# Expert tiles of a fused attention and MoE kernel: rows gathered in quarters and turned on VectorE

## The chip, the cores and the metric

One of the cores of a Trainium2 chip runs the whole program. The metric is the device time of one execution, in microseconds (us).

## The reference

Two layers are computed on T = 4096 rows of D = 512 (float32). Each is a layer norm, an attention s, a feed-forward g, and x + s * silu(g). The change touches the routed experts of the first layer's feed-forward, which are, cut to what matters:

```python
weights, selected_experts = top 6 of 32 experts per row (out of 2 of 4 groups), weights divided by their sum
xs = x_exp[sort_idx]                       # rows sorted by expert
g = ragged_dot(xs, w_gate, group_sizes)    # 512 -> 352
u = ragged_dot(xs, w_up, group_sizes)
d = ragged_dot(silu(g) * u, w_down, group_sizes)   # 352 -> 512
expert_out = sum over the 6 of d * weight
```

## The kernel before

The program runs in phases: phase_front (norm, projections, router), phase_attend, phase_experts, phase_mix, phase_last. Only phase_experts and a line of first_slots (in phase_attend) are touched.

**Tiles.** The pairs of row and expert are sorted into tiles of 128 slots; a tile belongs to one expert, and an expert has at least MINT = 4 tiles. With these inputs there are 208 tiles. The tables env.ids (row number of each slot), env.wslot (its weight) and env.first (first tile of each expert, and loop counts) are in SBUF. Slots that no row uses point to spare rows.

**One tile, in seven steps.** (1) POOL gathers its 128 rows of 2 KB from xn_d in HBM into xs, one of two buffers (`gather`, L1287), and when PE has used the tile before, copies xs to xg (`pass_on`, L1297). (2) PE turns xg by four transposes of 128x128 into psX (L1426). (3) ACT rounds psX to the upper half of xT (L1479), and DVE subtracts to get the lower half (L1528): each float32 product is made as three products of such halves (`mm3`, L106 to L108). (4) PE makes gate and up, 24 products of 352 columns into psG and psU. (5) ACT makes silu (sg, L1487), DVE the product h (L1536). (6) PE turns h into psH (`turn_h`, L1407), ACT and DVE split it (hT, L1468 and L1519), and PE makes the down product, 9 products of 512 columns into psY (`down`). (7) DVE copies psY to y (`out`, L1524), ACT scales it to yw (`weigh`, L1474), and POOL adds yw to acc_d in HBM by an indirect DMA (`add`, L1317).

**Order.** It is written out by hand. `experts` walks over the 32 experts, for each three written tiles and a hardware loop (Fori) over the others. In tile i an engine also does late parts of earlier tiles: PE does the transposes of i, down(i - 2), turn_h(i - 1), then gate and up of i. ACT does xT of i, hT of i - 1, yw of i - 2, then part(), then silu of i. part() is one third of the split of the next expert's weights into halves (L1459 and L1463 on ACT, L1511 and L1514 on DVE); only the first three tiles of an expert have it. The weights are loaded by SP, a third at a time, when xT_full says that PE has turned the tile.

**Buffers and queues.** xT, hT, y, yw, to (the row numbers of the scatter) and ws (the weights, one column) are single buffers. ACT may write yw again only when y_free says that the scatter before has landed, which POOL finds by waiting on y_out. POOL's loop in one turn does: wait that rows landed, wait for PE's transposes, copy xs to xg, gather the tile after next but one, wait for y_out and raise y_free, copy to, wait for yw, scatter, wait for yw again and copy ws (`weight`, L1306). All indirect DMAs, gathers and scatters, are issued by POOL, in its program's order. The semaphores of this phase start at CR = 3, so that `done(i)` is i + 4.

## Time and profile before

| | |
|---|---|
| median of 3 runs | 4164.4 us (4162.44 to 4164.52) |
| the profiled execution's own time | 4162.31 us |
| its span | 4160.5 us |
| PE busy | 3943.3 us, 95% of the span |
| DVE, ACT, POOL busy | 2128.3, 1653.8, 1404.1 us |
| DMA | 561.45 MB, mean 135 GB/s |

The span is the profiled execution from its first to its last instruction. An engine's busy time counts its rows; overlapping matmul rows count once. The granted clock of TensorE is given in tenths of full speed (2.4 GHz) or as a number from 0 to 1. The experts run from about 740 to 2185 us of the span. A row of an indirect DMA on POOL is the time in which POOL issues it, not the transfer.

### The profile page before, as it was taken

To read this page: it belongs to the slowest core of one execution; us is meant where nothing else is said; L and a number is where in the kernel's file an instruction comes from. 1 tells how busy PE (TensorE), PEld (TensorE's weight loads), DVE (VectorE), ACT (ScalarE), POOL (GpSimd) and SP (SyncE) were. 2 spreads that over 40 slices of the span, in tenths; PEclk is the share of its full clock that TensorE was granted. 3 is DMA by queue.
4 is the path that set the end of the run, shared out by engine and by line. 5 is a ranking of instruction groups with operands and counts; after the bars stand their busy time and mean duration, and the time that the engine had idled before them with its cause. 6 is when DMAs were issued, how large, how long until landed. Compare 5 with 4: busy or idle time off the path is not lost. (4 is left out here: it accounts for less than half of the span.)

```text
span 4160.5 us, 67726 instructions
## 1 busy us (share of the span) xinstructions
PE 3943.3 (95%) x22317; PEld 3414.9 (82%) x22318; DVE 2128.3 (51%) x4217; ACT 1653.8 (40%) x3268; POOL 1404.1 (34%) x2073
## 2 busy tenths in 40 slices
PE   8969988899999999999997999998999999999998
PEld 6757777799899999989985888886788888788887
DVE  7768887444444444444436556564433334334333
ACT  3357776344434444334333434333322222222222
POOL 0035555555555555555550344443000000000000
PEclk9989999899999999999998999999999999999999
DMA  9989875555555656556645545443333133132221
GB/s 337 340 207 205 180 151 110 132 125 126 122 117 126 131 126 132 119 117 134 144 73 188 170 161 185 147 155 109 96 107 104 59 102 113 53 102 79 84 86 43
DMA packets 352043, 561.45 MB, mean 135 GB/s; under 512 B 33217, under 2 KB 198753, under 8 KB 347618
## 3 DMA queue, kind: packets, MB, share of 16 engines
q1 hardware_dynamic: 282898, 394.19, 31.9%
q0 software_dynamic: 68944, 164.62, 18.4%
q8 instruction: 121, 1.98, 0.2%
q14 instruction: 80, 0.66, 0.1%
HBM read 384.36 MB, written 174.34 MB: 134 GB/s over the span
## 5 line engine op out<-in xcount | busy, mean ns | idle before, releaser
L2482 POOL DMA_DIRECT2D out<-d_res x32 | 17.3, 542 | 1253.7 <-DVE d_res L2718 1253.7
L1317 POOL DMA_INDIRECT acc_d<-e_yw,e_to x208 | 335.9, 1615 | 288.2 <-ACT e_yw L1474 271.7
L2664 DVE TENSOR_TENSOR d_h<-d_sg,d_psU 128x512 f32<-128x512 f32 x136 | 93.5, 687 | 508.8 <-PE d_psU L108 450.1
L1536 DVE TENSOR_TENSOR e_h<-e_sg,e_psU 128x352 f32<-128x352 f32 x208 | 108.2, 520 | 397.1 <-ACT e_sg L1487 397.0
L106 PE MATMUL e_psG<-e_gu,e_xT 128*128 128x352 f32 x832 | 289.3, 348 | 12.3 <-DVE e_xT L1528 12.0
L107 PE MATMUL e_psG<-e_gu,e_xT 128*128 128x352 f32 x832 | 272.2, 327 | 0.0
L108 PE MATMUL e_psG<-e_gu,e_xT 128*128 128x352 f32 x832 | 271.2, 326 | 0.0
L106 PE MATMUL e_psU<-e_gu,e_xT 128*128 128x352 f32 x832 | 270.7, 325 | 0.0
L107 PE MATMUL e_psU<-e_gu,e_xT 128*128 128x352 f32 x832 | 269.9, 324 | 0.0
L1287 POOL DMA_INDIRECT e_xs<-xn_d,e_idx x209 | 209.9, 1004 | 170.9 <-POOL e_idx L1284 166.6
L108 PE MATMUL e_psU<-e_gu,e_xT 128*128 128x352 f32 x832 | 266.5, 320 | 0.0
L106 PE MATMUL e_psY<-e_wd,e_hT 128*128 128x512 f32 (+1 forms) x624 | 263.0, 421 | 1.2 <-DVE e_hT L1519 1.2
L1487 ACT ACTIVATE e_sg<-e_psG 128x352 f32<-128x352 f32 x208 | 96.2, 463 | 418.4 <-PE e_psU L108 418.4
L2593 ACT ACTIVATE d_hT<-d_h 128x512 fp32r<-128x512 f32 x136 | 86.0, 632 | 438.8 <-DVE d_h L2664 380.8
L107 PE MATMUL e_psY<-e_wd,e_hT 128*128 128x512 f32 (+1 forms) x624 | 249.0, 399 | 0.0
L1468 ACT ACTIVATE e_hT<-e_psH 128x384 fp32r<-128x384 f32 x208 | 102.1, 491 | 368.7 <-PE e_psH L1407 368.7
L108 PE MATMUL e_psY<-e_wd,e_hT 128*128 128x512 f32 (+1 forms) x624 | 246.4, 395 | 0.0
L2586 ACT ACTIVATE d_sg<-d_psG 128x512 f32<-128x512 f32 x136 | 81.3, 598 | 413.0 <-PE d_psG L108 413.0
L106 PE MATMUL d_psY<-d_wd,d_hT 128*128 128x512 f32 x576 | 226.9, 394 | 6.5 <-DVE d_hT L2673 6.5
L107 PE MATMUL d_psY<-d_wd,d_hT 128*128 128x512 f32 x576 | 225.0, 391 | 0.0
L108 PE MATMUL d_psY<-d_wd,d_hT 128*128 128x512 f32 x576 | 224.9, 390 | 0.0
L1524 DVE COPY e_y<-e_psY 128x512 f32<-128x512 f32 x208 | 143.6, 690 | 153.0 <-PE e_psY L108 153.0
(465 smaller groups left out, 11795.2 us busy)
## 6 DMA issues: line engine op xcount, KB each, us to landing
b_gu_raw<-in_wgu SPq DMA_DIRECT2D x116, 512.0 KB, 3.7
d_gu_raw<-in_wgu SPq DMA_DIRECT2D x68, 512.0 KB, 3.2
a_q<-qk_d SPq DMA_DIRECT2D x96, 256.0 KB
a_k<-qk_d SPq DMA_DIRECT2D x96, 256.0 KB, 4.7
e_rawgu<-in_w_gate SPq DMA_DIRECT2D x32, 704.0 KB, 6.0
e_rawgu<-in_w_up SPq DMA_DIRECT2D x32, 704.0 KB, 5.8
xT_d<-f_xT SPq DMA_DIRECT2D x16, 1024.0 KB, 8.8
qk_d<-f_q SPq DMA_DIRECT2D x16, 1024.0 KB, 6.5
```

Of the source, the lines that this page charges most:

```text
L106: pe.matmul(out, lhs[0], rhs[1], start=first, stop=False, **kw)
L107: pe.matmul(out, lhs[1], rhs[0], start=False, stop=False, **kw)
L108: return pe.matmul(out, lhs[0], rhs[0], start=False, stop=last, **kw)
L1287: pool.indirect_dma_start(rows[:, :], None, env.xn_d, bass.IndirectOffsetOnAxis(ap=idx[k][:, :].bitcast(U32), axis=0))\
L1317: pool.indirect_dma_start(env.acc_d, bass.IndirectOffsetOnAxis(ap=to[:, :].bitcast(U32), axis=0), yw[:, :], None, compute_op=ALU.add).then ...
L1468: act.activation(hT[0][:, :, :], psH[:, :, :], ACT.Copy).then_inc(hT_hi, 1)
L1487: act.activation(sg[:, :], psG[:, 0:M], ACT.Silu).then_inc(sg_ready, 1)
L1524: dve.tensor_copy(y[:, :], psY[:, :]).then_inc(y_ready, 1)
L1536: dve.tensor_tensor(hv[:, :], sg[:, :], psU[:, 0:M], ALU.mult).then_inc(h_ready, 1)
L2586: act.activation(sg[q % 2][:, :], psG[:, :], ACT.Silu).then_inc(sg_ready, 1)
L2593: act.activation(h2[q % 2][0][:, :], h1[:, q, :] if q < NF else hv[q % 2][:, :], ACT.Copy).then_inc(h_hi, 1)
L2664: ins = dve.tensor_tensor(hv[q % 2][:, :], sg[q % 2][:, :], psU[:, :], ALU.mult)
```

## The change

A row of xn_d is seen as four quarter rows of 128 elements. For each tile POOL issues four gathers instead of one: gather n brings, into partition 32 * q + t, quarter q of row 32 * n + t of the tile. For this a table idq holds four numbers per slot and tile (4 * row + q); it is made once, ahead of the experts, by four products on PE with repeated pieces of the identity (copies) and four operations on DVE. ACT copies xs to xg (`pass_on`, which now is ACT's), reordering nothing, and raises x_passed. DVE then turns every block of 32 by 32 (`turn_x`), from xg into xf, and xf holds x turned, with its 512 features in an order that the host also gives to the rows of w_gate and w_up. PE has no transposes of x any more, and psX is gone; ACT and DVE split xf instead of psX.

Other moves: the copies to and ws go from POOL to ACT, into `weigh`; POOL's loop raises y_free (`freed`) ahead of the gathers, no longer behind them; SP's weight loads wait for xT_split; the count of POOL's loop is changed with it (mid_i).

The diff, cut to its core:

```diff
+QP, HB = 4, 32
...
-                do(dve.tensor_scalar(mid_i[:, :], first_f[:, E + 1:E + 2], -2.0, None, ALU.add))
+                do(dve.tensor_copy(mid_i[:, :], first_f[:, E + 1:E + 2]))
...
-        idx = [sb(f"e_idx{i}", [P, 1], I32) for i in range(3)]
+        idq = sb("e_idq", [P, MAXT, QP], I32)
+        part_no = sb("e_part_no", [P, 1])
+        idx = [sb(f"e_idx{i}", [P, QP], I32) for i in range(2)]
         to = sb("e_to", [P, 1], I32)
         ws = sb("e_ws", [P, 1])
 
-        xs = [sb(f"e_xs{i}", [P, D]) for i in range(2)]
-        xg = sb("e_xg", [P, D])
+        xsb = sb("e_xs", [P, 2, QP, KC * HB])
+        xs = [xsb[:, i, :, :] for i in range(2)]
+        xg = sb("e_xg", [P, QP, KC, HB])
+        xf = sb("e_xf", [P, KC, P])
         xT = [sb(f"e_xT{h}", [P, KC, P], F32R) for h in range(2)]
         sg = sb("e_sg", [P, M])
         hv = sb("e_h", [P, M])
         hT = [sb(f"e_hT{h}", [P, MC, P], F32R) for h in range(2)]
         y = sb("e_y", [P, D])
         yw = sb("e_yw", [P, D])
-        psX = ps("e_psX", [P, KC, P])
         psH = ps("e_psH", [P, MC, P])
         psG = ps("e_psG", [P, D])
         psU = ps("e_psU", [P, D])
         psY = ps("e_psY", [P, D])
 
         pt = ps("t_pt", [P, NIDS, 2, P])
+        psQ = ps("t_psQ", [P, D])
+        quarters = (psQ, psG, psU, psY)
+        copies = y[:, :].rearrange("p (n c) -> p n c", n=QP)
+        ids_f = xf[:, :, :].rearrange("p c t -> p (c t)")[:, 0:MAXT]
...
+            pool.wait_ge(cleared, 1)
+            pool.tensor_copy(copies.rearrange("p n (q t) -> p n q t", q=QP),
+                             env.ident[:, :].rearrange("p (n t) -> p n t", n=QP).unsqueeze(2).to_broadcast([P, QP, QP, HB]))\
+                .then_inc(copies_ready, 1)
             end = first_of(pool, E + 1, MAXT - 3, E * MINT - 3)
             one = lambda i: slice(i, i + 1) if isinstance(i, int) else bass.ds(i, 1)
 
-            def gather(i, rows, landed, k, again=0):
-
-
-                pool.tensor_copy(idx[k][:, :], env.ids[:, one(i)]).then_inc(idx_ready, 1)
-                pool.wait_ge(idx_ready, i + 1 + again)
+            def gather(i, b):
+
+                pool.tensor_copy(idx[b][:, :], idq[:, one(i), :].rearrange("p o q -> p (o q)")).then_inc(idx_ready, 1)
+                pool.wait_ge(idx_ready, i + 1)
                 pool.sem_inc(passed, 1)
-                pool.indirect_dma_start(rows[:, :], None, env.xn_d,
-                                        bass.IndirectOffsetOnAxis(ap=idx[k][:, :].bitcast(U32), axis=0))\
-                    .then_inc(landed, 16)
-
-            def pass_on(i, b, n, ahead=2):
-
-                pool.wait_ge(xs_in[b], 16 * n)
+                for n in range(QP):
+                    pool.indirect_dma_start(xs[b][:, n, :], None, quarter_rows,
+                                            bass.IndirectOffsetOnAxis(ap=idx[b][:, n:n + 1].bitcast(U32), axis=0))\
+                        .then_inc(xs_in[b], 16)
+
+            def confirm(b, n):
+
+                pool.wait_ge(xs_in[b], 16 * QP * n)
+                pool.sem_inc(landed, 1)
+
+            def next_rows(j, b):
+
+                pool.wait_ge(x_passed, j + 1)
                 pool.sem_inc(passed, 1)
-                pool.wait_ge(xT_full, done(i - 1))
-                pool.sem_inc(passed, 1)
-                pool.tensor_copy(xg[:, :], xs[b][:, :]).then_inc(xg_ready, 1)
-                pool.wait_ge(xg_ready, i)
-                pool.sem_inc(passed, 1)
-                gather(i + ahead, xs[b], xs_in[b], b, 2 - ahead)
-
-            def weight(i):
-
-                pool.wait_ge(yw_ready, done(i - 1))
-                pool.sem_inc(passed, 1)
-                pool.tensor_copy(ws[:, :], env.wslot[:, one(i)]).then_inc(ws_ready, 1)
+                gather(j + 2, b)
+
+            def freed(i):
+
+                pool.wait_ge(y_out, 16 * i)
+                pool.sem_inc(y_free, 1)
 
             def add(i):
 
-                if not isinstance(i, int) or i:
-                    pool.wait_ge(y_out, 16 * i)
-                    pool.sem_inc(y_free, 1)
-                pool.tensor_copy(to[:, :], env.ids[:, one(i)]).then_inc(to_ready, 1)
                 pool.wait_ge(yw_ready, done(i))
                 pool.wait_ge(to_ready, i + 1)
                 pool.sem_inc(passed, 1)
                 pool.indirect_dma_start(env.acc_d, bass.IndirectOffsetOnAxis(ap=to[:, :].bitcast(U32), axis=0),
                                         yw[:, :], None, compute_op=ALU.add).then_inc(y_out, 16)
-            pool.wait_ge(listed, 2 * NIDS)
-            weight(0)
-            gather(0, xg, x0_in, 2)
-            gather(1, xs[1], xs_in[1], 1)
-            gather(2, xs[0], xs_in[0], 0)
-
-            pairs_of = first_of(pool, E + 2, (MAXT - 10) // 2, (E * MINT - 5) // 2)
+            quarter_rows = env.xn_d.rearrange("t (q n) -> (t q) n", q=QP)
+            pool.wait_ge(listed, QP + 2 * NIDS + 1)
+            gather(0, 0)
+            gather(1, 1)
+            confirm(0, 1)
+
+            pairs_of = first_of(pool, E + 2, (MAXT - 10) // 2, (E * MINT - 3) // 2)
             over = first_of(pool, E + 3, 2, 1)
-            pass_on(1, 1, 1)
-            pass_on(2, 0, 1)
-            pass_on(3, 1, 2)
-            add(0)
-            weight(1)
+            for j in range(3):
+                confirm((j + 1) % 2, (j + 1) // 2 + 1)
+                next_rows(j, j % 2)
             with pool.Fori(0, pairs_of) as r:
                 for b in range(2):
 
-                    i = 2 * r + 1 + b
-                    pass_on(i + 3, b, r + 2 + b)
+                    i = 2 * r + b
+                    confirm(b, r + 3)
+                    freed(i)
+                    next_rows(i + 3, 1 - b)
                     add(i)
-                    weight(i + 1)
+            confirm(0, pairs_of + 3)
 
             with pool.Fori(0, over) as r:
-                i = 2 * pairs_of + 1 + r
-                pass_on(i + 3, 0, pairs_of + 2 + r, 1)
+                i = 2 * pairs_of + r
+                freed(i)
                 add(i)
-                weight(i + 1)
-            for k in range(3):
+            for k in range(1, 3):
+                freed(end + k)
                 add(end + k)
-                if k < 2:
-                    weight(end + k + 1)
             pool.wait_ge(y_out, 16 * end + 48)
-
-            pool.wait_ge(xs_in[0], 16 * (pairs_of + over) + 32)
-            pool.sem_inc(passed, 1)
-            pool.wait_ge(xs_in[1], 16 * pairs_of + 48)
             pool.sem_inc(passed, 1)
 
...
-                sp.wait_ge(xT_full, done(start + part))
+                sp.wait_ge(xT_split, done(start + part))
...
             def tile(i, b, old, j, part):
-                if isinstance(i, int) and i == 0:
-                    pe.wait_ge(x0_in, 16)
-                else:
-                    pe.wait_ge(xg_ready, i)
-                pe.wait_ge(xT_split, done(i - 1))
-                for c in range(KC):
-                    ins = pe.transpose(psX[:, c, :], xg[:, c * P:(c + 1) * P], env.ident[:, :])
-                ins.then_inc(xT_full, 1)
                 if old is not None:
                     down(i - 2, old)
                 if old is not None or j:
                     turn_h(i - 1)
                 part()
+                if isinstance(i, int) and i == 0:
+                    pe.wait_ge(listed, QP + 2 * NIDS + 1)
                 pe.wait_ge(xT_split, done(i))
                 pe.wait_ge(h_ready, done(i - 1))
...
+            pe.wait_ge(copies_ready, 1)
+            pe.wait_ge(listed, 2 * NIDS + 1)
+            for n in range(QP):
+                ins = pe.matmul(quarters[n][:, 0:MAXT], copies[:, n, :], ids_f, start=True, stop=True)
+            ins.then_inc(quarters_full, 1)
...
             def weigh(i):
-                act.wait_ge(y_free, done(i - 1))
+                one = slice(i, i + 1) if isinstance(i, int) else bass.ds(i, 1)
+                act.wait_ge(y_free, done(i))
+                if isinstance(i, int) and i == 0:
+                    act.wait_ge(listed, 2 * NIDS + 1)
+                act.activation(to[:, :], env.ids[:, one], ACT.Copy).then_inc(to_ready, 1)
+                act.activation(ws[:, :], env.wslot[:, one], ACT.Copy).then_inc(ws_ready, 1)
                 act.wait_ge(y_ready, done(i))
                 act.wait_ge(ws_ready, done(i))
                 act.activation(yw[:, :], y[:, :], ACT.Copy, scale=ws[:, 0:1]).then_inc(yw_ready, 1)
 
+            def pass_on(i):
+                b = slice(i % 2, i % 2 + 1) if isinstance(i, int) else bass.ds(i % 2, 1)
+                act.wait_ge(landed, i + 1)
+                if not isinstance(i, int) or i:
+                    act.wait_ge(turned, i)
+                act.activation(xg[:, :, :, :].rearrange("p n c f -> p n (c f)"),
+                               xsb[:, b, :, :].rearrange("p o n m -> p (o n) m"), ACT.Copy).then_inc(x_passed, 1)
+
+            def begin(e):
+                if isinstance(e, int) and e == 0:
+                    pass_on(0)
+
             def tile(i, b, old, j, part):
                 act.wait_ge(gu_full, done(i - 1))
-                act.wait_ge(xT_full, done(i))
-                act.activation(xT[0][:, :, :], psX[:, :, :], ACT.Copy).then_inc(xT_hi, 1)
+                act.wait_ge(turned, i + 1)
+                act.activation(xT[0][:, :, :], xf[:, :, :], ACT.Copy).then_inc(xT_hi, 1)
                 if old is not None or j:
                     hi_h(i - 1)
                 if old is not None:
                     weigh(i - 2)
                 part()
+                pass_on(i + 1)
...
+                    dve.wait_ge(quarters_full, 1)
+                    dve.wait_ge(numbered, QP)
+                    for n in range(QP):
+                        dve.tensor_scalar(idq[:, :, n], quarters[n][:, 0:MAXT], float(QP), part_no[:, 0:1],
+                                          ALU.mult, ALU.add).then_inc(listed, 1)
...
+            def turn_x(i):
+                dve.wait_ge(x_passed, i + 1)
+                dve.wait_ge(xT_split, done(i - 1))
+                dve.transpose(xf[:, :, :].rearrange("p c (n t) -> p n c t", n=QP), xg[:, :, :, :]).then_inc(turned, 1)
+
             def tile(i, b, old, j, part):
                 dve.wait_ge(xT_hi, done(i))
-                dve.tensor_tensor(xT[1][:, :, :], psX[:, :, :], f(xT[0][:, :, :]), ALU.subtract).then_inc(xT_split, 1)
+                dve.tensor_tensor(xT[1][:, :, :], xf[:, :, :], f(xT[0][:, :, :]), ALU.subtract).then_inc(xT_split, 1)
                 if old is not None:
                     out(i - 2)
                 if old is not None or j:
                     lo_h(i - 1)
                 part()
+                turn_x(i + 1)
...
-    for name in ("w_gate", "w_up", "w_down"):
-        laid[name] = a["L0_ffn_" + name]
+    for name in ("w_gate", "w_up"):
+        laid[name] = a["L0_ffn_" + name].reshape(E, QP, KC, HB, M).transpose(0, 2, 1, 3, 4).reshape(E, D, M)
+    laid["w_down"] = a["L0_ffn_w_down"]
```

Where instructions come to stand is read from the two programs. POOL, one turn of its loop over tiles, before: e_xg is the copy, e_idx and e_xs the gather, e_to the scatter's row numbers, acc_d the scatter.

```order
L1297 COPY e_xg<-e_xs 128x512
L1284 ISA
L1284 COPY e_idx<-ids 128x1
L1287 DMA e_xs<-xn_d,e_idx 128x512
L1311 REGISTER_ALU
L1313 REGISTER_ALU
L1313 COPY e_to<-ids 128x1
L1315 REGISTER_ALU
L1317 DMA acc_d<-e_yw,e_to 4224x512
L1306 ISA
L1306 COPY e_ws<-wslot 128x1
```

And POOL's turn of the same loop now (L1317 is the row that ends the wait in `freed`):

```order
L1317 REGISTER_ALU
L1296 ISA
L1296 COPY e_idx<-e_idq 128x4
L1297 REGISTER_ALU
L1300 DMA e_xs<-xn_d,e_idx 128x128 x4
L1323 REGISTER_ALU
L1325 DMA acc_d<-e_yw,e_to 4224x512
```

The wait on the scatter before (y_out, L1311 before, L1317 now) stood between gather and scatter and stands ahead of the gathers; the copies of x, to and ws have left POOL; there are four gathers.

ACT, the third tile of an expert, before:

```order
L1479 ACTIVATE e_xT<-e_psX 128x512
L1468 ACTIVATE e_hT<-e_psH 128x384
L1474 ACTIVATE e_yw<-e_y,e_ws 128x512
L1463 ACTIVATE e_wd<-e_rawd 128x1536
L1487 ACTIVATE e_sg<-e_psG 128x352
```

And now:

```order
L1497 ACTIVATE e_xT<-e_xf 128x512
L1469 ACTIVATE e_hT<-e_psH 128x384
L1476 ISA
L1476 ACTIVATE e_to<-ids 128x1
L1477 REGISTER_ALU
L1477 ACTIVATE e_ws<-wslot 128x1
L1480 ACTIVATE e_yw<-e_y,e_ws 128x512
L1464 ACTIVATE e_wd<-e_rawd 128x1536
L1487 ISA
L1487 ACTIVATE e_xg<-e_xs 128x512
L1504 REGISTER_ALU
L1506 ACTIVATE e_sg<-e_psG 128x352
```

The copy of x to xg, on which POOL's next gathers wait, stands on ACT behind yw, and in three tiles of each expert behind a third of the weight split as well.

## Rows read from the trace of the kernel before

**Rows 1.** Busy by stretch (PE, PEld, DVE, ACT, POOL), then PEclk: experts, and behind

```profile
790.00:2184.00 1394.00, 1372.04 (x8078) 1269.06 (x8076) 641.97 (x898) 560.65 (x898) 798.27 (x1209) 1.00 0.57 123
2184.00:2200.00 16.00, 2.21 (x5) 1.82 (x6) 1.23 (x1) 1.58 (x2) 5.82 (x10) 0.50 0.36 87
```

**Rows 2.** Timeline, PE, one tile: start us, us, engine, line, op

```profile
1501.70 0.41 PE L106 MATMUL e_psG<-e_gu,e_xT 128*128 128x352 f32 x1
...
1505.66 0.60 PE L1426 MATMUL e_psX<-ident,e_xg 128*128 128x128 f32 x4
...
1506.01 0.48 PE L106 MATMUL e_psY<-e_wd,e_hT 128*128 128x512 f32 x1
...
1506.33 0.40 PE L107 MATMUL e_psY<-e_wd,e_hT 128*128 128x512 f32 x1
...
1508.20 0.49 PE L1407 MATMUL e_psH<-ident,e_h 128*128 128x128 f32 x3
...
1508.44 0.41 PE L106 MATMUL e_psG<-e_gu,e_xT 128*128 128x352 f32 x1
```

**Rows 3.** Timeline, POOL and ACT, the last scatters, with no gathers left

```profile
2171.18 1.58 POOL L1317 DMA_INDIRECT acc_d<-e_yw,e_to  x1 [1.63 <-ACT e_yw L1474]
...
2176.20 0.72 ACT L1474 ACTIVATE e_yw<-e_y,e_ws 128x512 f32<-128x512 f32 x1 [0.27 <-POOLq L1312]
...
2177.77 1.56 POOL L1317 DMA_INDIRECT acc_d<-e_yw,e_to  x1 [1.24 <-ACT e_yw L1474]
...
2184.32 1.57 POOL L1317 DMA_INDIRECT acc_d<-e_yw,e_to  x1 [1.24 <-ACT e_yw L1474]
```

**Rows 4.** Timeline, ACT's yw and POOL, one tile of the full loop

```profile
1502.43 0.72 ACT L1474 ACTIVATE e_yw<-e_y,e_ws 128x512 f32<-128x512 f32 x1
...
1504.04 1.60 POOL L1317 DMA_INDIRECT acc_d<-e_yw,e_to  x1 [1.31 <-ACT e_yw L1474]
...
1505.09 0.76 POOL L1306 COPY e_ws<-wslot 128x1 f32 x1
...
1507.31 0.18 POOL L1284 COPY e_idx<-ids 128x1 int32 x1 [0.26 <-POOL e_xg L1297]
...
1508.29 1.00 POOL L1287 DMA_INDIRECT e_xs<-xn_d,e_idx  x1 [0.80 <-POOL e_idx L1284]
```

**Rows 5.** Groups of instructions on ACT: count | busy us, mean ns | idle before

```profile
L1459 ACT ACTIVATE e_gu<-e_rawgu 128x1408 fp32r<-128x1408 f32 x64 | 87.8, 1373 | 11.6 <-PEq L88 11.3 <-issue 0.3
L1463 ACT ACTIVATE e_wd<-e_rawd 128x1536 fp32r<-128x1536 f32 x32 | 47.0, 1470 | 0.0
...
L2593 ACT ACTIVATE d_hT<-late_h 128x512 fp32r<-128x512 f32 x8 | 5.0, 623 | 4.3 <-PE d_psY L108 4.3
...
L2057 ACT ACTIVATE stat<-c_var 128x4 f32<-128x4 f32 x8 | 1.7, 208 | 31.8 <-DVE c_var L2131 31.8
```

**Rows 6.** Timeline, POOL in the attention stage, indirect DMAs behind one another

```profile
487.12 0.95 POOL L820 DMA_INDIRECT ids_d<-a_pair,a_slot  x1 [0.30 <-issue]
488.38 0.96 POOL L820 DMA_INDIRECT ids_d<-a_pair,a_slot  x1 [0.30 <-issue]
```

**Rows 7.** The scatter's line: duration ns min/median/max, and time to landing

```profile
L1317 POOL DMA_INDIRECT acc_d<-e_yw,e_to x208: 1560/1602/2808, 763.3 to 2184.3; - x104
...
DMA to landing us min/median/max: 4.6/4.9/9.8
```

**Rows 8.** Groups of instructions on DVE

```profile
L1524 DVE COPY e_y<-e_psY 128x512 f32<-128x512 f32 x208 | 143.6, 690 | 153.0 <-PE e_psY L108 153.0
```

**Rows 9.** Timeline, PE behind the experts, two products at the lower clock

```profile
2199.23 0.63 PE L106 MATMUL b_psG<-b_x,b_gu 128*128 128x512 f32 x1
...
2199.66 0.63 PE L107 MATMUL b_psG<-b_x,b_gu 128*128 128x512 f32 x1
```

**Rows 10.** Timeline, POOL, the first gather and the first scatter

```profile
739.15 1.02 POOL L1287 DMA_INDIRECT e_xg<-xn_d,e_idx  x1 [0.85 <-POOL e_idx L1284]
...
763.32 1.64 POOL L1317 DMA_INDIRECT acc_d<-e_yw,e_to  x1 [1.48 <-ACT e_yw L1474]
```

21 lines of the change are left out of this document (14 added, 7 removed).

## Prediction

> **What bounds the kernel now.** I read the stretch of the experts in the view of busy times by stretch first, then one tile in the timeline, then POOL's and ACT's rows in the same timeline, and last the end of the stretch, where no gathers are left. TensorE is busy for 1372.0 of 1394.0 us at a granted clock of 1.00 [rows 1]: the stage is bound by PE. One tile without a weight split takes 6.74 us, from the first gate product at 1501.70 to the next tile's at 1508.44. Of that the four transposes into psX take 0.35 us (1505.66 to 1506.01), and the first down product behind them takes 0.32 instead of the usual 0.24 us [rows 2]. So 0.35 to 0.43 us per tile is all that PE can give back. There are 208 tiles: over 207 of them that is 72 to 89 us.
>
> The second loop matters more. yw is one buffer: a scatter-add must land before ACT may write yw again. Where POOL has no gathers left, scatters start at 2171.18, 2177.77 and 2184.32, 6.6 us apart, and ACT begins yw 5.02 us after the scatter's start (2176.20) [rows 3]. In the full loop they are 6.74 us apart too, and POOL puts its one gather between a scatter's start (1504.04) and its landing [rows 4]. So the scatter loop is already within 0.2 us of PE's time, and it stays hidden only because the gather fits into the landing time.
>
> **The change, part by part.**
>
> PE: the transposes go, 0.35 to 0.43 us per tile, off a path that PE then no longer sets.
>
> POOL's order. In the new loop a turn is: wait that the last gather landed, freed(i) (wait that scatter i-1 landed, then y_free), wait x_passed for tile i+3, four gathers for tile i+5, scatter i. On ACT, weigh(i) waits for y_free, and the copy into xg that raises x_passed (pass_on(i+3)) stands behind weigh(i). So each turn is one serial ring: scatter lands, ACT weighs, ACT copies x, POOL gathers four times, POOL scatters. Nothing in it overlaps. Its links, for a tile without a split:
> - Scatter's start to ACT's release: 5.02 us [rows 3].
> - ACT's two new one-column copies (to, ws): the nearest rows are copies of four columns, about 0.21 us [rows 5]; 0.40 for both.
> - yw: 0.72 us [rows 3], less the 0.07 by which ACT's rows overlap: 0.65.
> - xs to xg on ACT: 0.62 us, as the copy of 128x512 from SBUF [rows 5].
> - POOL wakes: its own copy follows its own copy after 0.26 us; a DMA follows an ACT result 0.05 us later than one of its own (0.89 after yw's end at 1503.15, against 0.80) [rows 4]. I take 0.30.
> - Index copy 0.18, then 0.80 to the first gather's start [rows 4].
> - Four gathers. One is 1.00 us [rows 4]. The only indirect DMAs back to back stand in the attention stage: 0.96 us with 0.30 between them [rows 6]. 4 x 1.30 = 5.20 us to the scatter's start. If the 0.30 vanished it would be 4.00; if each had its 0.80 again, 7.2.
> Sum: 5.02 + 0.40 + 0.65 + 0.62 + 0.30 + 0.18 + 0.80 + 5.20 = 13.17 us, against 6.74.
>
> The Trainium skill ("DMA: Bandwidth & Descriptors", Rules: many small transfers) tells one to coalesce and says that under 64 KB a transfer is mostly overhead. It speaks against this change, and the trace bears it out: 256 KB in one gather and 1 KB in one id scatter both cost POOL 1.0 us [rows 4, 6]. The same page (Anatomy of one DMA) gives 2.0 us plus bytes over 436 GB/s for a software DMA, 2.6 us as an estimate for the scatter; the trace shows 5.02 here, and its landing 4.6 at best and 4.9 in the median [rows 7]. By the page the ring would be some 2.4 us shorter and the total near 5110; the measurement decides.
>
> Splits: for 31 experts ACT's part() stands between weigh and pass_on, so 2 x 1.37 + 1.47 = 4.21 us [rows 5] lie in the ring: 131 us in all. Before, they lay beside PE. A register load in one of those parts may add up to 1 us per expert; 0 to 31 us, I take 0.
>
> DVE: turn_x is added. No transpose on DVE is in this trace. Nearest row: a copy of 128x512, 0.69 us [rows 8]; I bound it by 0.5 and 1.4 us and take 0.7. It runs while POOL issues, so it costs nothing; if the ring were gone it would delay the h product in the split tiles. The lower half of xT now reads xf in SBUF: no change in price.
>
> PE's clock: PE will be busy for 6.3 of 13 to 14 us. Behind the experts, after PE had been idle, the clock was granted at 0.50 (1.2 GHz) [rows 1], and a 512-column product took 0.43 us instead of 0.24 [rows 9], so all of PE's work would take 6.3 x 0.43 / 0.235 = 11.5 us, still under 13.2. A fallen clock costs nothing while the ring is that long.
>
> SP's weight loads wait for xT_split instead of xT_full, some 2 us later in a turn twice as long: nothing.
>
> Start: the first gather starts at 739.15 and the first scatter at 763.32, 24 us apart [rows 10]. Now the new numbering stands first (PE's four products, five more DVE operations, about 3 us by their size), then six gathers of 0.98 + 5.20 us (37 us) and four waits for a landing, some 2.5 us each behind the last issue. That gives 50 us, or 25 us later; bounds 13 (no landing wait shows) and 33.
>
> **Sum.** 203 turns have gathers in them, 4 at the end have none (6.57 + 0.40 = 7.0 each). 203 x 13.17 + 131 + 4 x 7.0 = 2832 us from the first scatter to the last. Before it was 2184.32 - 763.32 = 1421 us [rows 3, 10]. 2832 - 1421 + 25 = +1436 us, the mean turn 13.8 us. The profiled execution took 4162.3 us, 2.1 below the median of the three runs (4164.4). 4162.3 + 1436 = 5598; I say 5600 us. The stages behind start later and are otherwise the same.
>
> **Rivals.**
> 1. Heavier transfers (chance 0.13). The ring is as above, but four times as many descriptors, of 512 bytes, delay the landings, or the issue keeps its 0.8 us gap between gathers. The longest landing of a scatter was 9.8 us [rows 7], which speaks for it; that no more bytes move than before speaks against. At 2.0 to 3.5 us more per turn, x 203: 6000 to 6300 us.
> 2. POOL bound, but not serial (0.05). If x_passed did not wait for y_free, the landing would hide behind the gathers, and a turn would be POOL's own time: 0.30 + 0.18 + 0.80 + 5.20 + about 1.05 for the scatter (a copy starts 1.05 us after it [rows 4]) = 7.5 us against a mean of 1421 / 207 = 6.86. 207 x 0.66 + 25: about 4325 us. Against it is the order in which ACT's program has weigh before pass_on, in every turn.
> 3. Faster (0.02). PE sheds 0.4 us, and gathers are issued so quickly that they and the scatter's landing overlap; then the scatter loop of 6.57 us is what is left, 0.17 below PE's time, 35 us less, and with the longer start some 4150 us. It needs all four gathers, the index copy and its gap within about 5 us and beside the landing. The point from which it decides: a gather under about 0.8 us, and pass_on not behind weigh. Both speak against it.
> 4. Gathers issued without gaps, or a shorter chain on ACT (0.10): 11.7 to 12.0 us a turn, 5300 to 5360 us.
>
> **How the numbers follow.** The forecast has 0.70, its own range 5400 to 5900. For 8 in 10 I go down to rival 4's upper part and up into rival 1: 5330 to 6080 us. Everything but rivals 2 and 3 lies far on the slower side, and rival 2 is slower too. Two runs of this kernel can be told apart from about 0.2%, 8 us. Faster 0.02, same 0.01, slower 0.97.
>
> **What would show it.** Scatter rows 13 to 14 us apart, and 14.5 in tiles with a split. Between them four gather rows, each about 1.0 us and 1.3 apart. ACT's first copy (to) idle for some 5 us with POOL's queue as releaser; POOL's index copy released by ACT's xg; PE idle for half of the stretch, waiting for DVE's h or xT, perhaps at a lower clock. The expert stage takes some 2850 us instead of 1430. It is wrong if gathers for tile i+5 are issued before scatter i-1 has landed (rival 2), if the gathers' spacing is near 1.8 us or the scatter lands 7 us after its start (rival 1), or if scatters are under 7 us apart (rival 3).

## The result, and the profile after

The changed kernel takes 5639.4 us (median of 4 runs, 5638.5 to 5642.2), the kernel before 4163.8 beside it (4 runs, 4162.4 to 4164.5). The ratio is 1.355, with a 95% interval from 1.353 to 1.357. The prediction was 5600, 0.7% too low. Of the kernel before, one later run took 6617.5 us at a mean granted clock of 0.56; it is left out of every comparison here.

The views below answer to those shown of before. First the busy times by stretch (columns as in [rows 1]): the experts, and in the middle of one tile the part before and the part after PE's clock rises.

```profile
790.00:3600.00 2810.00, 1777.01 (x7236) 1539.80 (x7236) 733.46 (x1096) 724.07 (x1496) 1205.52 (x1206) 0.74 0.29 61
3604.00:3607.30 3.30, 3.30 (x11) 3.30 (x12) 0.98 (x2) 0.39 (x1) 2.38 (x4) 0.50 0.19 45
3607.70:3611.50 3.80, 3.80 (x22) 3.37 (x20) 0.00 (x0) 0.00 (x0) 1.73 (x2) 1.00 0.40 43
```

No engine is busy all the time any more: PE is at 1777 of 2810 us where it was at 1372 of 1394 [rows 1], and POOL, though it issues four gathers per tile, at 1206. This tile begins at a granted clock of 0.50 (1.2 GHz), behind 4.35 us in which PE was idle, and has 1.00 (2.4 GHz) later on; over the whole stretch the mean is 0.74.

The chain of waits, from 800 to 3600 us (engine, what waited, for whom: us in total, times, longest):

```profile
ACT e_to L1476 <- POOLq L1318: 1726.2, 201, 10.0
POOL e_idx L1296 <- ACT e_xg L1487: 1194.5, 200, 8.4
...
PE e_psH L1409 <- DVE e_h L1569: 1002.0, 200, 7.4
```

These rows are links of one ring. ACT waits for the word that the scatter has landed (POOL's queue, L1318), 8.6 us in the mean of 201 times. POOL waits for ACT's xg, 6.0 us in the mean. PE waits for h, which waits for ACT's sg, which stands behind both in ACT's order.

POOL's timeline, two turns without a weight split (start us, us, engine, line, operation, idle time before it and its releaser):

```profile
3595.02 1.63 POOL L1325 DMA_INDIRECT acc_d<-e_yw,e_to  x1 [0.30 <-issue]
3602.05 0.18 POOL L1296 COPY e_idx<-e_idq 128x4 int32 x1 [5.40 <-ACT e_xg L1487]
3603.03 0.99 POOL L1300 DMA_INDIRECT e_xs<-xn_d,e_idx  x1 [0.80 <-POOL e_idx L1296]
3604.33 0.95 POOL L1300 DMA_INDIRECT e_xs<-xn_d,e_idx  x1 [0.30 <-issue]
3605.59 0.96 POOL L1300 DMA_INDIRECT e_xs<-xn_d,e_idx  x1 [0.30 <-issue]
3606.85 0.95 POOL L1300 DMA_INDIRECT e_xs<-xn_d,e_idx  x1 [0.30 <-issue]
3608.10 1.64 POOL L1325 DMA_INDIRECT acc_d<-e_yw,e_to  x1 [0.30 <-issue]
...
3621.10 1.63 POOL L1325 DMA_INDIRECT acc_d<-e_yw,e_to  x1 [0.30 <-issue]
```

ACT and DVE between the first two of these scatters:

```profile
3599.91 0.20 ACT L1476 ACTIVATE e_to<-ids 128x1 int32 x1 [8.50 <-POOLq L1318]
3600.01 0.19 ACT L1477 ACTIVATE e_ws<-wslot 128x1 f32 x1
3600.30 0.72 ACT L1480 ACTIVATE e_yw<-e_y,e_ws 128x512 f32<-128x512 f32 x1
3601.07 0.63 ACT L1487 ACTIVATE e_xg<-e_xs 128x512 f32 x1
...
3601.73 0.71 DVE L1556 STREAM_TRANSPOSE e_xf<-e_xg 128x512 f32<-128x512 f32 x1 [9.73 <-ACT e_xg L1487]
```

The whole turn can be read off: the scatter starts at 3595.02 and ACT goes on 4.89 us later; the two small copies and yw follow, xg at 3601.07, POOL's index copy at 3602.05, the first gather 0.98 us behind it, three more 1.25 to 1.30 us apart, and the next scatter at 3608.10. That is 13.08 us, where a turn took 6.74 us with its one gather beside the landing [rows 4]. The turn of x takes 0.71 us on DVE (0.708 in the mean of 209) and lies beside POOL's issue.

In tiles with a split, POOL and DVE:

```profile
1809.71 0.83 POOL L1296 COPY e_idx<-e_idq 128x4 int32 x1 [6.73 <-ACT e_xg L1487]
1811.34 0.99 POOL L1300 DMA_INDIRECT e_xs<-xn_d,e_idx  x1 [0.80 <-POOL e_idx L1296]
...
1824.78 1.06 POOL L1296 COPY e_idx<-e_idq 128x4 int32 x1 [6.75 <-ACT e_xg L1487]
```

```profile
1808.87 1.63 DVE L1538 TENSOR_TENSOR e_gu<-e_rawgu,e_gu 128x1408 fp32r<-128x1408 f32 x1 [10.26 <-ACT e_gu L1460]
1810.41 0.70 DVE L1556 STREAM_TRANSPOSE e_xf<-e_xg 128x512 f32<-128x512 f32 x1
...
1824.03 1.76 DVE L1541 TENSOR_TENSOR e_wd<-e_rawd,e_wd 128x1536 fp32r<-128x1536 f32 x1 [10.37 <-ACT e_wd L1464]
```

The same copy of four numbers takes 0.83 and 1.06 us here. Each time it ends within 0.05 us of the end of DVE's subtraction (1810.54 and 1810.50; 1825.84 and 1825.79). 92 of the 209 copies stand beside such a subtraction, and all 92 end so.

The start and the end of the stretch on POOL:

```profile
747.02 1.56 POOL L1296 COPY e_idx<-e_idq 128x4 int32<-128x4 int32 x1 [11.88 <-DVE e_idq L1534]
749.44 1.02 POOL L1300 DMA_INDIRECT e_xs<-xn_d,e_idx  x1 [0.86 <-POOL e_idx L1296]
...
798.20 1.65 POOL L1325 DMA_INDIRECT acc_d<-e_yw,e_to  x1 [0.30 <-issue]
...
3648.21 1.56 POOL L1325 DMA_INDIRECT acc_d<-e_yw,e_to  x1 [5.30 <-ACT e_yw L1480]
3655.07 1.55 POOL L1325 DMA_INDIRECT acc_d<-e_yw,e_to  x1 [5.30 <-ACT e_yw L1480]
3662.10 1.55 POOL L1325 DMA_INDIRECT acc_d<-e_yw,e_to  x1 [5.47 <-ACT e_yw L1480]
```

So the whole difference has its place: from the first scatter to the last 3662.1 - 798.2 = 2863.9 us against 1421.0, +1442.9; and the first scatter stands at 798.2 instead of 763.3, +34.9. Together +1477.8; the spans differ by 5637.2 - 4160.5 = 1476.7.

### The profile page after: what moved, and what is told of

It is laid out like the page before. It is cut to its first block and busy times, and to the rows that moved or that the text cites. A ratio compares the mean times of both kernels' runs of the same rounds, so it can differ in the third digit from the quotient of the medians.

```text
span 5637.2 us, 66789 instructions
## 1 busy us (share of the span) xinstructions
PE 4370.8 (78%) x21493; PEld 3701.3 (66%) x21494; DVE 2229.2 (40%) x4435; ACT 1827.2 (32%) x3893; POOL 1829.5 (32%) x2076
## 5 line engine op out<-in xcount | busy, mean ns | idle before, releaser
L1409 PE MATMUL e_psH<-ident,e_h 128*128 128x128 f32 (+1 forms) x624 | 184.7, 433 | 1031.4 <-DVE e_h L1569 1031.2
L1300 POOL DMA_INDIRECT e_xs<-xn_d,e_idx x836 | 804.2, 962 | 357.7 <-issue 191.1
L1409 PEld LDWEIGHTS e_psH<-ident,e_h 128*128 128x128 f32 (+1 forms) x624 | 97.0, 200 | 1121.5 <-DVE e_h L1569 1121.4
L1476 ACT ACTIVATE e_to<-ids 128x1 int32 (+1 forms) x208 | 42.2, 203 | 1774.0 <-POOLq L1318 1774.0
L1556 DVE STREAM_TRANSPOSE e_xf<-e_xg 128x512 f32<-128x512 f32 x209 | 148.0, 708 | 1124.5 <-ACT e_xg L1487 1124.5
L1296 POOL COPY e_idx<-e_idq 128x4 int32 (+1 forms) x209 | 107.8, 516 | 1236.6 <-ACT e_xg L1487 1215.8
L107 PE MATMUL e_psG<-e_gu,e_xT 128*128 128x352 f32 x832 | 436.3, 524 | 42.6 <-DVE e_xT L1560 23.7
L108 PE MATMUL e_psG<-e_gu,e_xT 128*128 128x352 f32 x832 | 396.1, 476 | 0.0
L109 PE MATMUL e_psG<-e_gu,e_xT 128*128 128x352 f32 x832 | 390.4, 469 | 0.0
L1538 DVE TENSOR_TENSOR e_gu<-e_rawgu,e_gu 128x1408 fp32r<-128x1408 f32 x64 | 103.9, 1625 | 625.3 <-ACT e_gu L1460 625.2
L107 PEld LDWEIGHTS e_psG<-e_gu,e_xT 128*128 128x128 f32 x832 | 260.6, 313 | 130.9 <-DVE e_xT L1560 115.2
L107 PE MATMUL e_psU<-e_gu,e_xT 128*128 128x352 f32 x832 | 295.2, 355 | 0.0
L108 PE MATMUL e_psU<-e_gu,e_xT 128*128 128x352 f32 x832 | 288.4, 347 | 0.0
L109 PE MATMUL e_psU<-e_gu,e_xT 128*128 128x352 f32 x832 | 282.0, 339 | 0.0
L108 PEld LDWEIGHTS e_psG<-e_gu,e_xT 128*128 128x128 f32 x832 | 268.3, 323 | 0.0
L109 PEld LDWEIGHTS e_psG<-e_gu,e_xT 128*128 128x128 f32 x832 | 262.3, 315 | 0.0
```

Of the source, the lines that this page charges most:

```text
L107: pe.matmul(out, lhs[0], rhs[1], start=first, stop=False, **kw)
L108: pe.matmul(out, lhs[1], rhs[0], start=False, stop=False, **kw)
L109: return pe.matmul(out, lhs[0], rhs[0], start=False, stop=last, **kw)
L1296: pool.tensor_copy(idx[b][:, :], idq[:, one(i), :].rearrange("p o q -> p (o q)")).then_inc(idx_ready, 1)
L1300: pool.indirect_dma_start(xs[b][:, n, :], None, quarter_rows, bass.IndirectOffsetOnAxis(ap=idx[b][:, n:n + 1].bitcast(U32), axis=0))\
L1409: ins = pe.transpose(psH[0:k, c, :], hv[:, c * P:c * P + k], env.ident[:, :])
```

## The experiments

The theory is the serial ring: landing, ACT, POOL's four gathers, scatter, one behind the other. Its rivals in the trace were that the four gathers bind by POOL's time alone, that the landings grew with the number of descriptors, or that the turn on DVE costs something. The first three kernels take links out of the ring, and the fourth puts one into the kernel before. They ran once each, beside a kernel before that took 4155.7 us. What stands behind the last scatter takes 1971 to 1975 us in all four, and 1976 in the kernel before, so the differences lie in the experts. I give the time between scatters apart for tiles without and with a weight split (medians).

**One gather of whole rows.**

```diff
-                pool.tensor_copy(idx[b][:, :], idq[:, one(i), :].rearrange("p o q -> p (o q)")).then_inc(idx_ready, 1)
+                pool.tensor_copy(idx[b][:, 0:1], env.ids[:, one(i)]).then_inc(idx_ready, 1)
...
-                for n in range(QP):
-                    pool.indirect_dma_start(xs[b][:, n, :], None, quarter_rows,
-                                            bass.IndirectOffsetOnAxis(ap=idx[b][:, n:n + 1].bitcast(U32), axis=0))\
...
+                pool.indirect_dma_start(xs[b].rearrange("p n m -> p (n m)"), None, env.xn_d,
+                                        bass.IndirectOffsetOnAxis(ap=idx[b][:, 0:1].bitcast(U32), axis=0))\
...
```

> The changed kernel with one gather of whole 2 KB rows in place of four of quarter rows, in the same place of the same loop (it leaves the right order of x's elements out, so its values differ). Ring theory (scatter lands, ACT weighs, ACT copies x, POOL gathers, POOL scatters, all in series): a turn loses three issues of 1.26 us, from 13.05 to 9.3 us, and the start about 20 us; 203 x 3.78 + 20: about 4850 us. Rival, that only the number of gathers on POOL matters and the order is harmless: with one gather POOL has its old load, and the time is that of before, 4160 us, or less.

Measured: 4980.8 us, 130 us over my 4850, turns 9.1 and 13.2 us. The plain turn loses 3.9 us for three gathers: 1.3 us for each, with a quarter of the bytes or with all of them. The tiles with a split are 2.0 us longer than the 15.1 - 3.9 = 11.2 that the same saving would give, and there the trace shows a new thing (the scatter's line, start of the DMA to its landing). SP issues the next weight (704 KB) as soon as xT is split, and that now falls at the same moment as the scatter:

```profile
DMA to landing us min/median/max: 4.5/4.9/7.9
```

The 86 scatters whose start lies within 1 us of such a load's land after 6.65 us in the median, the 121 with no load near them after 4.75. In the changed kernel the four gathers push the scatter some 4 us behind the load, and 4.9 us is the median there too. That is most of the 2.0 us; no run moved the load alone.

**ACT passes x on before it weighs.**

```diff
             def tile(i, b, old, j, part):
                 ...
+                pass_on(i + 1)
                 if old is not None:
                     weigh(i - 2)
                 part()
-                pass_on(i + 1)
```

> The changed kernel with one move on ACT: pass_on(i + 1) ahead of weigh(i - 2) and part(). Ring theory: the scatter's landing (5.0 us) and POOL's gathers are still in series, since freed stands ahead of the gathers on POOL, but ACT's weigh, its copy of x and its weight split drop out. A turn is 5.0 + 0.2 + 0.2 to 0.9 + 0.8 + 5.1, about 11.4 us, with or without a split: about 5090 us. Rival, POOL bound without a ring: 5640, no change.

Measured: 5193.7 us, turns 11.3 and 12.6 us. ACT's 1.7 us and its split leave the ring, while landing and gathers are still one behind the other: POOL does its freed(i) first. The waits confirm it; POOL's index copy now waits for the scatter itself:

```profile
POOL e_idx L1296 <- DMA acc_d<-e_yw,e_to: 361.2, 100, 4.4
```

I had put all turns at 11.4 us. The 104 us over my 5090 lie in the tiles with a split; the fourth kernel shows why.

**The same, and POOL gathers before it waits for the landing.**

```diff
-                    freed(i)
                     next_rows(i + 3, 1 - b)
+                    freed(i)
                     add(i)
```

> As e2, and on POOL freed(i) moved behind the four gathers (where it stood in the kernel before). Ring theory: landing and gathers overlap; what is left is POOL's own time, 1.05 + 0.25 + 0.2 + 0.8 + 4 x 1.26 = 7.3 us, plus ACT's weigh behind the last gather, since y_free is raised only there: 8.3 us a turn if the wait is passed while the last gather is being issued, 9.2 if behind it; 4480 to 4670 us. Rival (the transfers of quarter rows are slow, and their landing decides): no less than 5000 us.

Measured: 4636.6 us, turns 7.7 and 9.4 us. That is within my range. One line on POOL and one on ACT are worth 1003 of the 1476 us. The four gathers are still there. What the change cost is thus the order of the waits above all, and only behind that the gathers. Why tiles with a split stay 1.7 us longer here is left open.

**The kernel before, with its landing waited for ahead of the gather.** The other direction: no quarters, PE's transposes kept, and only the wait for the landing put where the changed kernel has it.

```diff
+                    pool.wait_ge(y_out, 16 * i)
+                    pool.sem_inc(y_free, 1)
...
-                    add(i)
+                    add(i, True)
```

> The kernel before, with only POOL's wait for the scatter's landing and y_free moved ahead of pass_on (copy of x and gather), as in the change. Ring theory: landing and gather come in series: 5.0 + 0.1 + 0.62 + 0.25 + 0.18 + 0.8 + 1.0 + 0.19 + 0.8 = 8.9 us a turn instead of 6.86: about 4580 us. Rival, that the place of the wait is harmless as long as there is one gather: 4164 us.

Measured: 4745.3 us, turns 9.1 and 10.5 us instead of 6.7. A wait moved past one gather costs the kernel before 590 us. My expectation was 165 us too low, since I had put the tiles with a split at the plain turn. What lengthens them is the gather's own row on POOL, here in a tile with a split, and in the next without:

```profile
1797.34 1.76 DVE L1516 TENSOR_TENSOR e_wd<-e_rawd,e_wd 128x1536 fp32r<-128x1536 f32 x1 [6.69 <-ACT e_wd L1465]
1797.47 2.50 POOL L1287 DMA_INDIRECT e_xs<-xn_d,e_idx  x1 [0.81 <-POOL e_idx L1284]
...
1808.32 1.00 POOL L1287 DMA_INDIRECT e_xs<-xn_d,e_idx  x1 [0.80 <-POOL e_idx L1284]
```

90 of the 209 gathers take 1.5 to 2.5 us. Each of them starts while DVE subtracts for the weights, with both inputs in SBUF, and its row ends 0.85 to 0.88 us behind the subtraction's end, as if the gather were issued only then. In the kernel of the second experiment the same holds for 93 of 836 gathers, which end 0.82 to 0.84 us behind it. In the kernel before, 205 gathers stand beside DVE instructions with at most one input in SBUF, and all take 0.97 to 1.01 us.

**The ring undone as far as it goes, with four gathers.** Here yw, to and ws are double, ACT copies the indices two tiles ahead (nxt is i + 2) in pass_on, and the landing is waited for right before the next scatter. The kernel before took 4162.1 us beside this and the next two.

```diff
+        yw2 = sb("e_yw", [P, 2, D])
...
-                act.wait_ge(y_free, done(i))
+                act.wait_ge(y_free, done(i - 1))
...
+                act.activation(idx2[:, b, :].rearrange("p o q -> p (o q)"), idq[:, nxt, :].rearrange("p o q -> p (o q)"), ACT.Copy)\
+                    .then_inc(idx_next, 1)
```

> The changed kernel with the ring taken apart as far as four gathers let it: ACT passes x on ahead of weigh, and copies the row numbers for POOL two tiles ahead; yw, to and ws are double, so that ACT weighs while the scatter before still lands; POOL waits for the landing only right ahead of the next scatter, and for its gathers behind the second one. What is left of the ring theory is POOL's own issue time: a scatter (1.63 + 0.30 us) and four gathers of 1.26 us, 7.0 us a turn, over PE's 6.3: first scatter about 35 us later than before, 203 turns of 7.05: about 4235 us, still slower than before. Rival (PE's saved 0.4 us comes through once the order is right): 4090 to 4140 us.

Measured: 4265.9 us (4264.4 to 4267.2), ratio 1.025 [1.023, 1.027], 31 us over my 4235. POOL's timeline:

```profile
1800.42 1.61 POOL L1332 DMA_INDIRECT acc_d<-e_yw,e_to  x1 [0.30 <-issue]
1802.34 0.97 POOL L1306 DMA_INDIRECT e_xs<-xn_d,e_idx  x1 [0.30 <-issue]
1803.62 1.24 POOL L1306 DMA_INDIRECT e_xs<-xn_d,e_idx  x1 [0.30 <-issue]
1805.16 0.95 POOL L1306 DMA_INDIRECT e_xs<-xn_d,e_idx  x1 [0.30 <-issue]
1806.41 0.95 POOL L1306 DMA_INDIRECT e_xs<-xn_d,e_idx  x1 [0.30 <-issue]
1807.67 1.62 POOL L1332 DMA_INDIRECT acc_d<-e_yw,e_to  x1 [0.30 <-issue]
```

Every row waits only 0.30 us for its own issue: 1.9 us for the scatter and 5.1 to 5.3 for the gathers are 7.0 to 7.2 us, over the 6.74 of before. This is the floor that four gathers per tile set as long as POOL issues them. The mean turn is 7.24 us, since the lengthened gathers are there too, 92 of them over 1.2 us: 62 beside the weights' subtraction, and 30 others, as the one of 1.24 us above, beside DVE's subtraction for the lower half of xT (1803.34 to 1804.03). That one reads xf in SBUF since the change, and read PSUM before it.

**The same with one gather.** The gather's line as in the first experiment. The row number that each partition reads is that of slot p mod 32 of the tile, so 32 rows are read four times; bytes and descriptors are those of whole rows, and the gather lands after 3.4 us in the median, as in the first experiment with the tile's own rows.

> As e5_deep_four, with one gather of whole rows in place of the four (x's elements are left in another order, so the values differ). POOL then has 3.2 us a turn, the landing ring is 5.0 + 0.9 us, and PE's 6.3 us is the longest: 207 x 0.42 us less than before, some 20 us longer start, and 0 to 40 us for the DVE transpose in the split tiles: 4095 to 4135 us. It shows what taking the transposes off PE is worth when nothing else is in the way. If the saving on PE is less than read from one tile (0.35 us, no gain behind them), 4110 to 4150; if DVE or ACT binds in the split tiles, 4160 or more.

Measured: 4145.3 us (4141.9 to 4146.0), ratio 0.996 [0.995, 0.997]. That is 10 us over my 4095 to 4135. Plain tiles take 6.3 us from one gate product to the next, where it was 6.7, but tiles with a split take 7.2 in the median: DVE turns x behind its own 1.6 us of splitting, and PE waits for xT.

**The contention on the index copy.** The changed kernel, but the subtraction on DVE reads its second operand from one column of PSUM, so the weights' lower halves are other numbers. The edit for gate and up is the same.

```diff
-                    dve.tensor_tensor(wd[b][1][:, :, :], raw_d[b][:, :, :], f(wd[b][0][:, :, :]), ALU.subtract)\
+                    dve.tensor_tensor(wd[b][1][:, :, :], raw_d[b][:, :, :],
+                                      f(wd[b][0][:, :, :]) if start is None else psQ[:, 0:1].unsqueeze(2).to_broadcast([P, MC, D]), ALU.subtract)\
...
```

> The changed kernel with DVE's weight split reading a PSUM column as its second operand from the second expert on, in place of the rounded half in SBUF (the lower halves of the weights are left out, so the values differ); same number of elements. In the changed kernel POOL's index copy takes 0.8 to 1.1 us in the tiles with a split and 0.19 in the others. If it waits there for DVE's instruction with two SBUF inputs, it falls to 0.19 everywhere: 93 x 0.7 = 65 us less, about 5575 us. Rival (the longer copy comes from ACT, a DMA or the register set-up): 5639 us, copies unchanged.

Measured: 5584.5 us (5579.2 to 5587.0), ratio 1.342 [1.340, 1.344], so 55 us less than the changed kernel; turns with a split 14.4 instead of 15.1 us. The subtraction is as long as before, and the copy beside it short:

```profile
1804.80 0.19 POOL L1296 COPY e_idx<-e_idq 128x4 int32 x1 [6.69 <-ACT e_xg L1487]
```

```profile
1804.05 1.75 DVE L1541 TENSOR_TENSOR e_wd<-e_rawd,t_psQ 128x1536 fp32r<-128x1536 f32 x1 [10.11 <-ACT e_wd L1464]
```

DVE works from 1804.05 to 1805.80, and POOL's copy in the middle of it takes 0.19 us. So it is the second operand in SBUF that POOL's copy waits for, not DVE's work as such. 0.7 us in each of the 90 turns with a split would be 63 us; 14 us of them go into gathers, 38 of which now start beside DVE's subtraction for xT, which has both inputs in SBUF, and take up to 1.5 us. The Trainium skill ("SBUF — State Buffer", Who interferes with whom) states this: a VectorE instruction with two SBUF inputs contends with a GpSimd instruction that reads SBUF. The trace agrees, with 0.83 to 1.06 us against 0.19.

**The turn ahead of the split, with one gather and with four.** On DVE, turn_x(i + 1) ahead of part(), in both deep kernels. The kernel before took 4163.6 beside them (median of six runs).

> As e6_deep_one (one gather of whole rows), and DVE's turn_x ahead of its share of the weight split instead of behind it. In e6 the plain tiles ran at PE's pace (6.28 us from gate to gate), but tiles with a split took 7.05, more than before (6.77), since turn_x stood between the split and the product h. If that is what ate the gain, split tiles come to 6.3 to 6.5 us: 93 x 0.6 = 55 us less than e6's 4145, about 4090 us. Rival (in the split tiles ACT's longer programme binds, not DVE's order): 4130 to 4145.

Measured: 4108.7 us (4104.5 to 4111.6), ratio 0.987 [0.985, 0.988], 37 us less than the sixth kernel where I expected 55. Tiles with a split take 6.8 us in the median from gate to gate, not 6.3 to 6.5. With x's elements in the wrong places (as in the sixth kernel), it is a bound: so much is there if the quarters cost POOL nothing.

> As e5_deep_four with the same move on DVE. If POOL's issue time (7.0 us a turn) is the bound with four gathers, split or not, only the excess of its split tiles (7.2 to 7.4 over 7.0) can go: 93 x 0.2 to 0.4 = 20 to 35 us, 4230 to 4245; it stays slower than before. Rival (POOL is not the bound): below 4162.

Measured: 4274.6 us (4274.0 to 4281.6), ratio 1.027 [1.025, 1.029]. I expected 20 to 35 us less than 4265.9; nothing is gained, if anything a little lost. POOL's rows still fill the turn, 7.0 us in the median of the plain ones, so the place of turn_x on DVE has nothing to give.

**Quarters made by SP, through HBM.** If POOL's issue is the floor, another queue must do the rearranging. Every element of x is where the changed kernel has it.

```diff
+                for g in range(QP):
+                    dst = env.turn_d[b, :, :, g, :].rearrange("o q j m -> (o j) q m")
+                    sp.dma_start(dst, xsb[g * HB:(g + 1) * HB, b, :, :].rearrange("p o q m -> p (o q) m")).then_inc(written, 16)
...
+                sp.dma_start(xg[:, :, :, :].rearrange("p g c f -> p (g c f)"),
+                             env.turn_d[b, :, :, :, :].rearrange("o q j g m -> (o q j) (g m)")).then_inc(moved, 16)
```

> The order of the deep kernel with one gather and turn_x ahead of the weight split, but with every element of x where the changed kernel has it: POOL gathers whole rows by the plain ids (no numbering of quarters), SP writes them to HBM in four transfers of 64 KB, laid out as quarters, and reads them back in one transfer of 256 KB straight into xg; ACT's copy from xs to xg goes. Theory: what made the changed kernel slow is POOL's issue of four indirect DMAs and the ring around them, not the turning on VectorE; so SP's five plain transfers (0.55 us apart, 2.8 us per tile on a queue that is nearly idle) hide, PE sets the turn as in the deep kernel with one gather, about 6.4 to 6.5 us: 4110 us, between 4095 and 4130. Rival: 512 KB more per tile on the DMA engines, and 512 descriptors of 512 bytes among them, lengthen the landing of the scatter by over 0.5 us or that of xg beyond a turn; then the turn is set by a landing, 6.9 us or more, and the time is at or above the kernel before, 4165 to 4350 us, with ACT or DVE waiting for SP's transfers in the chain of waits.

Measured: 4193.8 us (4191.6 to 4201.3), ratio 1.008 [1.006, 1.009]: my 4110 was wrong, and the time lies in the rival's range. Plain turns are the 6.4 us that I expected, turns with a split 7.7. DVE's timeline:

```profile
1815.58 0.71 DVE L1587 STREAM_TRANSPOSE e_xf<-e_xg 128x512 f32<-128x512 f32 x1 [2.93 <-DMA e_xg<-turn_d]
1816.21 1.58 DVE L1569 TENSOR_TENSOR e_gu<-e_rawgu,e_gu 128x1408 fp32r<-128x1408 f32 x1
1817.71 0.51 DVE L1600 TENSOR_TENSOR e_h<-e_sg,e_psU 128x352 f32<-128x352 f32 x1
```

The read into xg lands late, and the turn in front of the split, right in the kernel where x was ready, now holds the split up.

**The landing told earlier.** Against the tenth kernel, in POOL's loop:

```diff
-                    next_rows(i + 3, 1 - b, lambda n: confirm(b, r + 3) if n == 0 else None)
+                    next_rows(i + 3, 1 - b)
                     freed(i)
+                    confirm(1 - b, r + 3 + b)
                     add(i, b)
```

> As the kernel whose rows are turned through HBM, with one change in POOL's order: the landing of a gather is told right ahead of the scatter that follows it, not ahead of the next gather, 2.8 us earlier in a turn. In that kernel DVE waited 1.7 us per plain tile and 2.9 us in a tile with a split for xg's read, SP's write of the next x began at 1806.36, behind the gather of the turn after, though that gather had started at 1800.37, and the read could only follow the write's landing at 1811.97, while DVE had freed xg at 1808.7. Theory: the late start of the write is what held the tiles with a split at 7.7 us, so with the write about 2.5 us earlier the read follows at once when DVE has freed xg, DVE's wait for it falls in the split tiles, and turns are 6.4 and about 6.6 us: 4115 us, between 4100 and 4135, under the kernel before by 1 per cent. Rival: the DMA engines, busy for 0.83 of the stretch, are what makes these landings long; then turns with a split stay over 7.3 us and the time stays over 4170.

Measured: 4575.9 us (4562.2 to 4579.2), ratio 1.098 [1.097, 1.100]. My 4115 missed it by 460 us. It is over the rival's 4170 too, but not for the rival's reason: the DMA engines are at 0.67 of the stretch here. POOL's timeline:

```profile
1802.89 1.59 POOL L1329 DMA_INDIRECT acc_d<-e_yw,e_to  x1 [5.66 <-ACT e_yw L1520]
1804.79 1.40 POOL L1303 DMA_INDIRECT e_xs<-xn_d,e_idx  x1 [0.30 <-issue]
1812.88 1.61 POOL L1329 DMA_INDIRECT acc_d<-e_yw,e_to  x1 [6.69 <-DMA e_xs<-xn_d,e_idx]
```

I had built the very ring that this study is about. A scatter may only go out when the gather in front of it has landed, and this gather, issued 1.9 us behind the scatter before, lands after 5.4 us in the median and 8.0 at most; in the eighth kernel, where it is issued 5.1 us behind the scatter, it is 3.4. So gather, landing and scatter stand one behind the other again, 8.2 and 9.4 us a turn.

**The split in the wait.** Back to the order of the tenth kernel, with turn_x behind part() on DVE.

> As the first kernel whose rows are turned through HBM (telling the landing ahead of the next gather, as there), with turn_x behind the weight split on DVE, not ahead of it. There DVE waited for xg's read in the tiles with a split (1812.65 to 1815.58), did the split behind the turn (1816.21, 1.58 us), and h came at 1817.71, with PE idle for 0.39 us before the turned h and 0.71 before the next gate product. The split's source is there at 1814.3. Theory: done in that wait, the split ends at 1815.9, the turn at 1816.6, h starts 1.1 us earlier, and PE's 1.1 us of idle time per tile with a split go; 93 such tiles, 84 to 100 us if nothing else is late: 4110 us, between 4095 and 4140, faster than the kernel before. Rival: the landing of the reads sets the turn (DMA engines at 0.83), and the later turn makes the next read later by the same amount; then tiles with a split stay at 7.4 us or more and the time at 4170 to 4200.

Measured: 4161.7 us (median of 11 runs, 4156.3 to 4167.9), ratio 1.000 [0.999, 1.001]. It is not the 4110 that I expected, and 32 us are won over the tenth kernel, not 84: plain turns 6.3 us, with a split 7.0 in the median but 7.3 in the mean. Busy times from 820 to 2000 us, first of this kernel, then of the eighth:

```profile
820.00:2000.00 1180.00, 1131.44 (x6252) 1012.85 (x6251) 647.61 (x947) 548.28 (x1292) 461.50 (x347) 1.00 0.82 202
```

```profile
820.00:2000.00 1180.00, 1157.26 (x6485) 1049.83 (x6484) 687.45 (x982) 649.72 (x1525) 468.66 (x360) 1.00 0.61 130
```

The DMA engines are at 0.82 instead of 0.61, and the scatter's landing is 5.5 us in the median instead of 4.9. This kernel computes all that the kernel before does, in the same time. Only the sixth and the eighth are faster (0.4 and 1.3%), and their x is not the tile's. That the HBM traffic takes what PE gives back fits these rows, but a kernel with fewer bytes on this way wasn't tried, so it is argued and not shown.

## Why the prediction was right, point by point

- **The ring.** Right: 13.05 us in the median of turns without a split, predicted 13.17. Links: scatter to ACT 5.06 us in the median (5.02), the two copies 0.39 (0.40), yw and xg 0.77 and 0.98 up to POOL's copy (0.65, and 0.62 + 0.30), four gathers and their start 0.98 + 5.07 (0.98 + 5.20). The experiments show it from the other side: three gathers fewer take 3.9 us off the turn (to 9.1), ACT's links 1.8 (to 11.3), and landing and gathers side by side another 3.6 (to 7.7, where POOL's own work is the limit); and putting one link into the kernel before lengthened that.
- **The splits.** Mis-sized: 15.1 us per such turn, not 14.5. The step at fault is that POOL's index copy was taken at 0.18 us in every tile, from a row without a split [rows 4]. Beside DVE's subtraction it is 0.83 to 1.06 us; the seventh experiment gives 55 us of it back. That more than covers the 32 us by which 2864 exceeds 2832, since the plain part of each turn is 0.12 us shorter than predicted, 24 us in all. So a part of the closeness of 5600 to 5639 is luck: two errors in the turns partly cancel.
- **The start.** Mis-sized: 35 us, predicted 25, above my upper bound of 33. The first gather came 10.3 us later (749.44 instead of 739.15 [rows 10]), where I had put 3 us for the numbering. From DVE's last copy into the tables (it ends at 739.99) to POOL's first index copy (747.02) the numbering takes 7.0 us: PE's four products 4.2 us, at a mean granted clock of 0.56, and DVE's four operations 2.6. Most of the other 3.3 us stand ahead of it and differ between kernels: with the same numbering the first gather stands at 745.7 in the first kernel and at 751.4 in the eighth, and without it at 741.3 in the tenth.
- **The end.** 6.9 to 7.0 us, predicted 7.0.
- **DVE and PE's clock.** turn_x took 0.71 us, predicted 0.7, and costs nothing in the ring; in the deep kernel with one gather its place on DVE is worth 37 us (4145.3 to 4108.7), as the prediction said of the tiles with a split. "No change in price" for the lower half of xT, which now reads xf in SBUF, holds for DVE and in the ring, but not in the fifth kernel, where it lengthens POOL's gathers. PE's clock fell to 1.2 GHz at the head of the tile shown; by the waits it cost nothing, since ACT waits there for POOL's queue (8.6 us) and not for PE.
- **The rivals.** The landing stayed at 4.9 us in the median (4.6 to 6.6), so rival 1 was out, and the gaps between gathers were 0.30, so rival 4 too. Rival 2 is what the fifth kernel is, and the third nearly: with the ring opened, POOL's time sets the turn, 7.0 and 7.7 us in the plain ones. Rival 3 needed gathers under 0.8 us; none was.
- **The landing by the Trainium skill** ("DMA: Bandwidth & Descriptors", Anatomy of one DMA), 2.6 us as an estimate for the scatter, would have given 5110 us. The trace does not agree, with 4.9 us in the median, and the measured figure decided rightly.

## What to carry to other kernels

Before a wait is moved past a transfer, write down the ring: what the wait releases, what that engine still has in front, and when the waiting engine can issue again. Moving one wait ahead of one gather cost 590 us here, while the whole work taken off PE was worth at most 89 (0.43 us in a plain tile), and 55 in the best kernel. A gather costs POOL 1.25 to 1.30 us here, be it of 64 or of 256 KB, and more beside a VectorE instruction with both inputs in SBUF. Splitting one into four must be paid from POOL's free time: with its scatter that is 7.0 us, and PE needs only 6.3. And a fix tuned in one kernel (the turn ahead of the split) can be the wrong way round in the next, if what it waits for has changed.
